# An fp32 identity product adds the last head's bias in every fourth key tile

**Trace summary.** One profiled execution on the slowest core, in us unless ns is written; L12 is line 12 of the kernel. 1 busy time (PEld: TensorE's weight loads), 2 busy tenths in 40 slices (PEclk: granted clock), 3 DMA queues, 4 the chain that ended last, 5 costly groups with the idle time before them and its releaser, 6 DMA issues. The chain is left out here.

```text
span 1010.6 us, 17954 instructions
## 1 busy us (share of the span) xinstructions
PE 804.7 (80%) x3956; PEld 337.9 (33%) x3956; DVE 916.3 (91%) x2146; ACT 653.4 (65%) x1219; POOL 765.4 (76%) x816
## 2 busy tenths in 40 slices
PE   3446889879779778789778789977788888888887
PEld 1223223223223223223222323312245555554554
DVE  3899889989999999989998989989599999999994
ACT  3432889979879879789878889956343433333332
POOL 2466769869769768788777877852589999999994
PEclk9877989989989989899999999988799999999999
DMA  8883122222212112122122022110202112111211
GB/s 292 297 257 112 59 64 64 79 63 63 79 48 68 64 58 74 53 78 74 53 79 69 26 78 73 53 47 17 63 6 64 57 43 71 52 52 52 62 32 47
DMA packets 58235, 76.90 MB, mean 76 GB/s; under 512 B 8168, under 2 KB 48752, under 8 KB 58176
## 3 DMA queue, kind: packets, MB, share of 16 engines
q1 hardware_dynamic: 53120, 63.74, 20.7%
q10 hardware_dynamic: 5056, 12.59, 3.5%
HBM read 58.08 MB, written 17.97 MB: 75 GB/s over the span
## 5 line engine op out<-in xcount | busy, mean ns | idle before, releaser
L1346 DVE CUSTOM_DVE_ANT_0 PS<-PS,arena 128x512 f32<-128x512 f32 x512 | 342.8, 708 | 1.4 <-PE PS L1719 1.2
L1719 PE MATMUL PS<-KS,QS 112*128 112x512 f16 x512 | 207.2, 411 | 92.3 <-DVE mx L1346 71.3
L1059 ACT ACTIVATE PT<-PT 128x512 f32<-128x512 f32 (+1 forms) x320 | 226.6, 710 | 31.8 <-DVE PT L1372 30.3
L1372 DVE TENSOR_TENSOR PT<-PS,arena 128x512 f32<-128x512 f32 x256 | 175.3, 687 | 37.1 <-PE PS L1752 31.0
L1752 PE MATMUL PS<-QS,KS 114*128 114x512 f16 x512 | 171.3, 401 | 15.7 <-ACT PT L1067 6.3
L679 POOL TENSOR_TENSOR PM<-PM,arena 128x512 f32<-128x512 f32 x120 | 150.7, 1272 | 30.1 <-ACT PM L1067 30.1
L679 POOL TENSOR_TENSOR PT<-PT,arena 128x512 f32<-128x512 f32 x120 | 151.8, 1274 | 24.1 <-ACT PT L1067 23.9
L1769 PE MATMUL PS<-PT,Vc 128*32 128x512 f32 x768 | 147.1, 646 | 18.6 <-ACT OT L1056 9.8
L1846 PE MATMUL PS<-WGU,XnT 128*128 128x512 f16 (+1 forms) x576 | 124.0, 371 | 28.4 <-DVE arena L1552 26.3
L1719 PEld LDWEIGHTS PS<-KS,QS 112*128 112x128 f16 x512 | 50.7, 99 | 280.5 <-DVE mx L1346 213.7
L1884 PE MATMUL PS<-WDN,arena 128*128 128x256 f32 (+1 forms) x384 | 99.3, 388 | 3.3 <-ACT arena L1154 3.3
(11 more groups left out here) (164 smaller groups left out, 1488.3 us busy)
## 6 DMA issues: line engine op xcount, KB each, us to landing
qk_d<-QHL SPq DMA_DIRECT2D x32, 256.0 KB, 2.1
QS<-qk_d SPq DMA_DIRECT2D x64, 128.0 KB, 2.8
KS<-qk_d SPq DMA_DIRECT2D x64, 128.0 KB, 2.7
arena<-rows_h ACTq DMA_DIRECT2D x4, 1792.0 KB, 11.1
X<-x SPq DMA_DIRECT2D x8, 512.0 KB, 3.6
MODL<-mod_d SPq DMA_DIRECT2D x16, 256.0 KB, 3.6
wraw<-x SPq DMA_DIRECT2D x8, 512.0 KB, 3.6
x_d<-wraw SPq DMA_DIRECT2D x8, 512.0 KB, 2.9
```

The lines of the kernel that those rows point to most:

```text
L1059: nc.scalar.activation(p, p, ACT.Exp).then_inc(done, 1)
L1346: nc.vector.tensor_tensor_reduce(out=score_bank(N_S * g + t), in0=score_bank(N_S * g + t), in1=G[:, HG * g + t // QT, x0:x0 + S][:, ::-1], ...
L1372: nc.vector.tensor_tensor(PT[:, u % 2, o, :], psT[:, o, :], H32[:, HG * g + OUTER[o], y0:y0 + S][:, ::-1], ALU.add)\
L1719: nc.tensor.matmul(score_bank(N_S * g + t), QS[0:ROWS_S, h, P * qt:P * (qt + 1)], KS[0:ROWS_S, h, :], start=True, stop=True).then_inc(s_re ...
```

**Old kernel.**

| quantity | value |
|---|---|
| median of three runs | 1011.9 us (1009.33 to 1017.34) |
| profiled execution | 1012.42 us, its span 1010.6 us |
| busy over the span: PE, DVE, ACT, POOL | 804.7, 916.3, 653.4, 765.4 us |
| busy from 200 to 700 us: PE, DVE, ACT, POOL | 411.05, 465.06, 416.27, 374.48 of 500 us |
| granted TensorE clock from 200 to 700 us | 0.93 |

**Reference program.**

```python
attn = (tok_attn + pos_attn[None]) / scale
rel = jnp.arange(S)[None, :] - jnp.arange(S)[:, None] + MAX_LEN
bias = bias_table[rel]
attn = attn + jnp.transpose(bias, (2, 0, 1))[None]
attn = jax.nn.softmax(attn, axis=-1)
out = jnp.einsum('bhqk,bkhd->bqhd', attn, tok_v)
```

**Change tried.** In the last of the four key tiles of a head group, head 3's bias is no longer added by DVE. PE first multiplies the fp32 identity with the fp32 bias slice into the PSUM bank and then accumulates the scores on it. ACT takes the exponential from that bank into `PT`. The bank is free for PE when that exponential is done. The waits that counted DVE's adds for head 3 count only those that are left.

```diff
--- before.py
+++ after.py
@@ -318,6 +318,14 @@
 
         OUTER = (0, HG - 1)
 
+        def bias_on_pe(u, o):
+            return o == 1 and u % QT == QT - 1
+
+        def biases_on_dve(b, u, o):
+            if o == 0:
+                return b * UNITS + u + 1
+            return b * (QT - 1) * NG + (QT - 1) * (u // QT) + min(u % QT + 1, QT - 1)
+
         def score_bank(t):
             return psS[:, 1 if t == NG * N_S - 1 else t % 3, :]
 
@@ -346,7 +354,7 @@
 
             for o in range(2):
                 eng.wait_ge(st_outer[o], UNITS * B)
-                eng.wait_ge(biased_outer[o], UNITS * B)
+                eng.wait_ge(biased_outer[o], biases_on_dve(B - 1, UNITS - 1, o))
             eng.wait_ge(biased_pool, 2 * POOL_UNITS)
             eng.wait_ge(biased_late, 2 * LEAD)
             eng.wait_ge(max_done, N_S * NG * B)
@@ -1076,8 +1084,12 @@
             def attend(b, u, last, prep=False):
                 nb, v, n = unit(b, u)
                 for o in range(2):
-                    act.wait_ge(biased_outer[o], n + 1)
-                    exp_biased(PT[:, v % 2, o, :], exp_outer[o])
+                    if bias_on_pe(v, o):
+                        act.wait_ge(st_outer[o], n + 1)
+                        nc.scalar.activation(PT[:, v % 2, o, :], psT[:, o, :], ACT.Exp).then_inc(exp_outer[o], 1)
+                    else:
+                        act.wait_ge(biased_outer[o], biases_on_dve(nb, v, o))
+                        exp_biased(PT[:, v % 2, o, :], exp_outer[o])
                     if not last or not late(b, u + 1):
                         copy_middle(*unit(b, u + 1)[0:2], o + 1)
                 if late(nb, v):
@@ -1414,7 +1426,8 @@
                 for what, k, g, idx in uses(b, u - 1, last) if u > 2 else ():
                     if what == "o":
                         divide(k, g, idx)
-                add_bias(nb, v, 1)
+                if not bias_on_pe(v, 1):
+                    add_bias(nb, v, 1)
                 if late(nb, v):
                     add_bias_late(nb, v)
                 if prep and u in (5, 16):
@@ -1745,12 +1758,16 @@
                         pe.wait_ge(biased_late, 2 * (u - 1 - LATE) + j)
                     elif j == 1:
                         pe.wait_ge(st_copied, 2 * n)
+                    elif j in OUTER and bias_on_pe(u - 1, o):
+                        pe.wait_ge(exp_outer[o], n)
                     elif j in OUTER:
-                        pe.wait_ge(biased_outer[o], n)
+                        pe.wait_ge(biased_outer[o], biases_on_dve(b, u, o) - (not bias_on_pe(u, o)))
                 if j == 2 and not late(b, u):
                     pe.wait_ge(st_copied, 2 * n + 1)
+                if j in OUTER and bias_on_pe(u, o):
+                    nc.tensor.matmul(bank, ident[:, :], H32[:, h, P * kt:P * kt + S][:, ::-1], start=True, stop=False)
                 nc.tensor.matmul(bank, KS[0:ROWS_ST, h, P * kt:P * (kt + 1)], QS[0:ROWS_ST, h, :],
-                                 start=True, stop=True).then_inc(st_outer[o] if j in OUTER else st_middle, 1)
+                                 start=not (j in OUTER and bias_on_pe(u, o)), stop=True).then_inc(st_outer[o] if j in OUTER else st_middle, 1)
 
             def weigh(b, u):
 
@@ -1856,7 +1873,7 @@
 
 
             for o in range(2):
-                pe.wait_ge(biased_outer[o], UNITS * B)
+                pe.wait_ge(biased_outer[o], biases_on_dve(B - 1, UNITS - 1, o))
             pe.wait_ge(biased_late, 2 * LEAD)
             f_gate_up(0, 0)
             outputs_T(B - 1, NG - 1, misc(B - 1, "o3", True))
```

**Predicted.** The prediction took DVE to set the pace between about 130 and 700 us, with PE a close second. Saved adds of 19 us, less 13 us of DVE waits on scores, gave a 6 us gain: 1006 us, range 992 to 1019.

**After the run.** Faster: a run takes 3.9% less time than it did.

The kernel takes 973.3 us after the change (median of four runs, 968.5 to 974.4) against 1010.6 us before (four runs). The ratio is 0.961, with a 95% interval of 0.955 to 0.966: 37 us faster. That is nearly twice the 19 us that all the removed adds cost together.

The account below looks back on a forecast made before the run.

Parts of the forecast that it names:

- DVE is busy for 93% of that, 4.4 us: Between about 130 and 700 us, a key tile takes 4.75 us; DVE was taken as pacer, busy 4.4 us of it.
- The saved adds: One DVE add removed from every fourth key tile, 32 at 0.60 us: 19 us saved, all on the path.
- The product at 1.0 us: Each new fp32 PE product of 512 columns in the changed tiles was estimated at 1.0 us, 32 us for all 32.
- 13 of the 19 us lost again: In changed tiles PE needs 4.9 us, DVE 3.8; DVE waits on scores lose 13 us, leaving a 6 us gain.
- The strongest other side: PE already paces around projections: 21 us of products on the path, at most 12 saved; 1021 us. Over 1% slower: chance 0.21.

**Why the prediction was wrong.**

The main cause of the measured outcome is an instruction that the diff doesn't touch and the prediction didn't count: the DVE product `nm = -mean * rstd`. It reads two SBUF operands and came, in nine of its twelve executions, just after GpSimd had begun a chain of four or five instructions without a gap, each working on SBUF; it stood 4.1 to 4.7 us until the chain ended. The change shifted DVE by some tenths of a microsecond against GpSimd, and all twelve now pass in at most 0.6 us: 40.8 us became 4.4 us. Moving that one instruction 0.6 us earlier in the kernel before, with nothing else changed, gave 978.0 us; moving it 0.6 us later in the kernel after lost most of the gain, 1001.7 us. With a maximum that reads one SBUF operand in its place (the layer norm's shift is then left out), the kernel before took 977.6 us. So some 32 of the 37 us come from this instruction, and 4 to 8 us from the change itself.

Point by point:

- **"DVE is busy for 93% of that, 4.4 us", read as work.** This is the step that failed. 40.8 us of DVE's busy time was the instruction `nm` standing still, and a 4.65 us record for 128x4 values could be seen in the timeline. The prediction took the durations of all instructions outside the diff as fixed. From that followed a range (992 to 1019 us) with no room for the loss or return of some 4 us per execution; the kernel after took 973.3 us.
- **The saved adds, 32 of 0.60 us, 19 us.** The number of adds and their cost hold: 32 are gone, and the group's busy time fell by 21.9 us, in which 0.09 us of each add overlaps with the next instruction.
- **The product at 1.0 us, estimated from 256-column products.** It was 1.02 us, 32.7 us for 32.
- **13 of the 19 us lost again, a gain of 6 us.** For the change alone the size is near what was measured, by three pairs of kernels. With `nm` on GpSimd in both the change gave 3.6 us, which is within the scatter of the runs. With `nm` on DVE and short in both it gave 4.7 us (978.0 and 973.3 us, each beside its own runs of the kernel before, and 7.8 us by their ratios of 0.969 and 0.961). With most `nm` held in both it gave 7.8 us, though `nm` then took 46.9 us with the change and 40.8 us without, so at equal stalls it would be more. The loss shows as longer idle time in front of the adds that are left: 10.7 us more (40.1 to 50.8 us) where `nm` is short on DVE, 9.0 us more where it is on GpSimd. With most `nm` held it doesn't show: 37.1 us without the change, 34.5 us with it, as PE can catch up during a stall. That it is the product that brings these waits isn't shown. With the change but without the products the idle time was 47.8 us, but in that run five `nm` stalled again.
- **The strongest other side, PE already the pacer around the projections and the kernel slower at 1021 us.** None of the pairs shows the change slower; PE did not become the pacer to that extent.
- **The clock** wasn't part of the sum. From 200 to 600 us the granted TensorE clock was 0.93 before and 0.99 after. It goes with the stalls: with `nm` moved earlier in the kernel before, and nothing else changed, it was 0.98, and with `nm` moved later in the kernel after it was 0.95.

How a stall reaches the clock is seen behind the last `nm` of the kernel before, which stands from 573.54 to 578.19 us. PE can't fill a bank before DVE frees one, so it stands too. Timeline of PE, with a score product of the first pass ahead of the stall and one behind it:

```profile
573.85 0.39 PE L1719 MATMUL PS<-KS,QS 112*128 112x512 f16 x1
...
578.91 0.61 PE L1719 MATMUL PS<-KS,QS 112*128 112x512 f16 x1 [4.16 <-DVE mx L1346]
```

And its windows; behind the five engines' busy times (PE, PEld, DVE, ACT, POOL) stands the granted clock:

```profile
560.00:573.00 13.00, 11.98 (x72) 4.41 (x73) 12.87 (x41) 11.53 (x22) 12.39 (x13) 1.00 0.13 41
...
579.00:583.00 4.00, 4.00 (x17) 1.64 (x17) 3.87 (x11) 2.76 (x6) 0.63 (x1) 0.50 0.00 0
```

After 4.16 us without work PE is granted 0.50, which is 1.2 GHz, and the same product takes 0.61 us, not 0.39. In these 4 us PE is busy all the time. So a stall of 4 us also slows PE behind it; what that costs was not measured alone. In all, a stall cost no more than its length: moving `nm` earlier made it 35.1 us shorter and the kernel 31.6 us faster.

**What to carry to other kernels.**

Look for small instructions with long records before adding up busy shares: an instruction of 128x4 values whose median is 4.08 us and whose minimum is 0.29 us is held up by something, and most of its busy time is a wait. Where DVE must read two SBUF operands while GpSimd runs back to back, issue it where GpSimd is idle, or take one operand from elsewhere: here moving one instruction by one place is worth 32 us, and the 32 adds taken from DVE 4 to 8 us. A change that shifts one engine by tenths of a microsecond can release or bring back such a stall, as the kernel without the products did, so compare the rows that the diff does not touch before crediting the change with its whole difference.

**What the runs showed of the hardware.**

- The stall isn't bounded by one GpSimd instruction. In the kernel before, `nm` waited nine times through a chain of four or five GpSimd instructions (4.07 to 4.66 us), though the longest single one took 1.28 us. The chained instructions have records that overlap by some 0.03 us, and `nm` ended at the first real gap.
- Not every boundary without a gap is closed. An `nm` that arrived while GpSimd ran the add ahead of its small instruction (`ML<-MF,MH`, 16x128) got through at the boundary between the two, after 0.58 us (kernel after, 202.46 us). One that arrived 0.04 us after the start of the small instruction waited 4.07 us (kernel before, 204.97 us).
- Three arrivals during the small instruction passed at once or behind it, all at the same place near 182 us: after 0.29 us in the kernel before, after 0.15 us with `nm` moved later in the kernel after, and after 0.29 us in the kernel without the products. The other 25 arrivals during it in these three runs were held for 4.0 to 4.7 us. What opens a boundary isn't settled by these runs.
- By the Trainium skill, "SBUF — State Buffer", section "SBUF: two separate sides", the first to start has the shared ports for its whole instruction, and the other is blocked. The measured stalls are longer than that by the rest of the chain, and the measurement decides.
